# Shared products moved behind the prefix sums, the experts' second halves copied by ScalarE, the last gates batched on VectorE

### What does this kernel compute?

```
h = layernorm(x) * (1 + ca) + sa                      # x: 4 x 256 x 256, f32
x = x + ga * attention(h)                             # window of 128, relu squared
h = layernorm(x) * (1 + cb) + sb
xn = rmsnorm(h) * norm_w                              # 1024 tokens of 256
scores = softmax(xn @ gate_w.T); take the top 4 of 32 experts, weights normed
buf[e, pos] = xn[token]                               # up to 256 slots an expert
g, u = split(buf @ w13);  eo = (silu(g) * u) @ w2     # 128 inner columns
routed[token] += eo[slot] * weight
shared = (silu(xn @ sh_gate) * (xn @ sh_up)) @ sh_down
out = x + gb * (h + routed + shared)
```

### What was edited?

On TensorE the inverse spread and the first shared down product move behind the prefix sums of the batch that follows them. The two halves of an expert's result go to two banks instead of one; VectorE copies the first half, ScalarE the second, and GpSimd waits for both. In the tail VectorE adds up three tiles instead of four and TensorE five instead of four, the last plane is loaded in another order of batches, every gate is multiplied on VectorE, some for two tiles at once, and there are five stores instead of eight.

```
-SCALED = (0, 2, 4, 6)
-SUMMED = (1, 3, 5, 7)
+SCALED = (5, 6, 7)
+SUMMED = (0, 1, 2, 3, 4)
+LAST_ORDER = (3, 2, 0, 1)
@@ SyncE
-                    for b in range(B):
+                    for b in LAST_ORDER:
                         sp.dma_start(contrib[:, k, NT * b:NT * b + NT, :], contrib_rows[k, b]).then_inc(last_loaded[b], 16)
...
-            for b in range(B):
-                sp.wait_ge(sum_gated, b + 1)
-                sp.dma_start(out_tiles[SUMMED[b]], res[:, SUMMED[b], :]).then_inc(stored, 16)
-                sp.wait_ge(acc_gated, b + 1)
-                sp.dma_start(out_tiles[SCALED[b]], res[:, SCALED[b], :]).then_inc(stored, 16)
-            sp.wait_ge(stored, 16 * TILES)
+            for i, (first, n) in enumerate(((6, 2), (5, 1), (4, 1), (0, 2), (2, 2))):
+                sp.wait_ge(out_ready, i + 1)
+                sp.dma_start(out_tiles[first:first + n].rearrange("n p d -> p n d"), res[:, first:first + n, :]).then_inc(stored, 16)
+            sp.wait_ge(stored, 16 * 5)
@@ TensorE
             shared_up(0)
-            spread_inverse(0)
             prefix(2)
             earlier_of(2)
+            spread_inverse(0)
             shared_up(1)
             tp_xn(3)
             logits_of(3)
-            spread_inverse(2)
-            shared_down(0)
             prefix(3)
             earlier_of(3)
             pe.wait_ge(earlier_ready, B)
             pe.matmul(counts_out, ones[:, :], earlier[:, B % 2, :], start=True, stop=True).then_inc(counts_mm, 1)
+            shared_down(0)
+            spread_inverse(2)
             shared_down(1)
@@ down
                 wait(pe, eo_ready, e - 1)
+                wait(pe, second_ready, e - 1)
 
                 def half(h):
-                    return pe.matmul(two((b_v, b_o)[u % 2])[:, h, :], act[:, u % 2, h * P:(h + 1) * P],
+                    return pe.matmul(((b_v, b_o), (b_sim, b_rt))[h][u % 2][:, 0:D], act[:, u % 2, h * P:(h + 1) * P],
                                      w2_sb[:, e, :], start=True, stop=True)
@@ TensorE, tail
-            for i, n in enumerate(SUMMED):
-                pe.matmul((b_q, b_k, b_v, b_o)[i][:, 0:D], ident[:, :], res[:, n, :], start=True, stop=False)
+            for o, first, n in ((b_q, 0, 2), (b_k, 2, 2), (b_v, 4, 1)):
+                pe.matmul(two(o)[:, 0:n, :], ident[:, :], res[:, first:first + n, :], start=True, stop=False)
...
+            for k in range(TOPK - 1):
+                pe.wait_ge(plane_loaded[k], 16)
+                for n in SUMMED:
+                    pe.matmul(total(n), diag[n][:, k, :], contrib[:, k, n, :], start=False, stop=False)
+            for n in (4, 0, 1, 2, 3):
+                pe.wait_ge(last_loaded[n // NT], 16)
+                pe.matmul(total(n), diag[n][:, TOPK - 1, :], contrib[:, TOPK - 1, n, :],
+                          start=False, stop=(n != 0 and n != 2)).then_inc(sum_mm, 1)
@@ VectorE, eo_evac
-                dve.tensor_copy(eo[:, u % XRING, :, :], two((b_v, b_o)[u % 2])).then_inc(eo_ready, 1)
+                dve.tensor_copy(eo[:, u % XRING, 0, :], (b_v, b_o)[u % 2][:, 0:D]).then_inc(eo_ready, 1)
@@ VectorE, tail
+            def gate(first, n, src):
+                dve.tensor_tensor(res[:, first:first + n, :], src, modB[:, first // NT, 3, None, :].to_broadcast([P, n, D]),
+                                  ALU.mult).then_inc(out_ready, 1)
+
+            add_plane(TOPK - 1, 1)
+            add_plane(TOPK - 1, 2)
+            dve.wait_ge(acc_step, len(SCALED) * (TOPK - 1) + 2)
+            gate(6, 2, res[:, 6:8, :])
+            add_plane(TOPK - 1, 0)
+            dve.wait_ge(acc_step, len(SCALED) * TOPK)
+            gate(5, 1, res[:, 5:6, :])
+            dve.wait_ge(sum_mm, 1)
+            gate(4, 1, two(b_v)[:, 0:1, :])
+            dve.wait_ge(sum_mm, 3)
+            gate(0, 2, two(b_q))
+            dve.wait_ge(sum_mm, 5)
+            gate(2, 2, two(b_k))
@@ ScalarE, experts: new, between silu(e) and xT_evac(e + 2)
+            def second_evac(e, u):
+
+                act_e.wait_ge(eo_mm, e + 1)
+                act_e.wait_ge(back_ready, e + 1)
+                act_e.activation(eo[:, u % XRING, 1, :], (b_sim, b_rt)[u % 2][:, 0:D], ACT.Copy).then_inc(second_ready, 1)
...
+                    if u:
+                        second_evac(e - 1, u - 1)
@@ GpSimd
                     pool.wait_ge(eo_ready, e + 1)
                     pool.wait_ge(back_ready, e + 1)
+                    pool.wait_ge(second_ready, e + 1)
...
-            for b in range(B):
-                pool.wait_ge(acc_step, len(SCALED) * (TOPK - 1) + b + 1)
-                pool.tensor_tensor(res[:, SCALED[b], :], res[:, SCALED[b], :], modB[:, b, 3, :], ALU.mult).then_inc(acc_gated, 1)
```

More of the change, by code:

```diff
@@ L182, in adaln_block @@
         diag = [xnT[:, :, :, :].rearrange("p b k t -> p (b k t)")[:, i * TOPK * P:(i + 1) * TOPK * P] for i in range(B)]
-        diag = [d.rearrange("p (k m) -> p k m", k=TOPK) for d in diag]
+        diag = [d.rearrange("p (k m) -> p k m", k=TOPK) for d in diag + [h_tok[:, 0:2, :].rearrange("p n d -> p (n d)")]]
         zeros = xin[:, :, :, :].rearrange("p r h n -> p (r h n)")
@@ L246, in adaln_block @@
             "xT_mm", "xT_ready", "gu_mm", "silu_done", "act_ready", "eo_mm", "eo_ready", "match_step", "back_ready")]
+        second_ready = sem("second_ready")
         returned = [sem(f"returned{r}") for r in range(XRING)]
@@ L253, in adaln_block @@
         last_loaded = [sem(f"last_loaded{b}") for b in range(B)]
-        acc_step, sum_mm, sum_gated, acc_gated = sem("acc_step"), sem("sum_mm"), sem("sum_gated"), sem("acc_gated")
+        acc_step, sum_mm, out_ready = sem("acc_step"), sem("sum_mm"), sem("out_ready")
         stored = sem("stored")
@@ L709, in _ @@
             pe.wait_ge(base_ready, B)
+            pe.matmul(b_rt[:, 0:D], ident[:, :], rows[:, 0, 0:D], start=True, stop=True)
             pe.wait_ge(count_ready, 4)
@@ L741, in _, with total @@
             pe.wait_ge(eo_ready, E)
-            for i, n in enumerate(SUMMED):
-                pe.matmul((b_q, b_k, b_v, b_o)[i][:, 0:D], ident[:, :], res[:, n, :], start=True, stop=False)
+            pe.wait_ge(second_ready, E)
+            def total(n):
+                return two((b_q, b_k, b_v)[n // NT])[:, n % NT, :]
+            for o, first, n in ((b_q, 0, 2), (b_k, 2, 2), (b_v, 4, 1)):
+                pe.matmul(two(o)[:, 0:n, :], ident[:, :], res[:, first:first + n, :], start=True, stop=False)
             for i in range(SPIN):
@@ L895, in ungate @@
                 js = slice(NT * b, NT * b + NT)
-                dve.wait_ge(inverse_spread, b + 1)
+                dve.wait_ge(inverse_spread, 2 * (b // 2) + 2)
                 dve.wait_ge(centred_done, NT * b + NT)
@@ L1207, in diagonals @@
                 act_e.wait_ge(wts_ready, 1)
-                act_e.wait_ge(sh_mm, i + 1)
+                if i < B:
+                    act_e.wait_ge(sh_mm, i + 1)
+                else:
+                    act_e.wait_ge(base_ready, 1)
                 for k in range(TOPK):
@@ L1221, in _ @@
             shared_silu(3)
-            for i in range(1, B):
+            for i in range(1, len(SUMMED)):
                 diagonals(i)
@@ L1239, in experts @@
             def experts(t):
+                first = isinstance(t, int) and t == 0
                 last = isinstance(t, int) and t == TRIPS - 1
@@ L1243, in experts @@
                     silu(e, u)
+                    if u:
+                        second_evac(e - 1, u - 1)
+                    elif not first:
+                        second_evac(e - 1, UNROLL - 1)
                     if not (last and u + AHEAD >= UNROLL):
@@ L1247, in _ @@
             expert_trips(act_e, experts)
+            second_evac(E - 1, UNROLL - 1)
         @block.gpsimd
```

### What does the profiler show before the change?

How to read it: one execution, slowest core, us unless ns; L and a number is a source line. 1 busy time by engine, 2 the same in 40 slices (tenths; PEclk the granted TensorE clock), 3 DMA queues, 4 the chain that set the end, 5 groups by cost and what they waited for, 6 DMA issues and landing times.

```text
span 185.8 us, 3485 instructions
## 1 busy us (share of the span) xinstructions
PE 151.2 (81%) x898; PEld 125.4 (67%) x898; DVE 111.4 (60%) x370; ACT 66.9 (36%) x151; POOL 85.1 (46%) x104
## 2 busy tenths in 40 slices
PE   7998887888868569982399999999999899696800
PEld 5456776777656457861389989999999789484600
DVE  6246697297998580861115567666687778524740
ACT  4234327235341440791134434454554455000000
POOL 7100000007877787475004757777877765720230
PEclk9999999999999985999569999999999999999995
DMA  5999699999999999952789965755545431299460
GB/s 160 396 376 424 228 381 415 425 385 352 379 374 380 368 309 366 384 183 96 232 221 273 319 215 154 237 154 150 166 151 155 134 126 61 82 366 398 175 227 0
DMA packets 31276, 48.21 MB, mean 259 GB/s; under 512 B 3935, under 2 KB 26245, under 8 KB 29840
## 3 DMA queue, kind: packets, MB, share of 16 engines
q1 hardware_dynamic: 26896, 37.72, 59.9%
q0 software_dynamic: 3792, 8.53, 12.3%
q10 hardware_dynamic: 560, 1.59, 2.3%
HBM read 29.59 MB, written 20.20 MB: 268 GB/s over the span
## 4 chain that ended last, share of the span: by engine, by line
PE 55%; DMA 16%; DVE 8%; issue 7%; ACT 4%; POOL 3%; SPq 1%; POOLq 1%; DVEq 0%; ACTq 0%
PE bank L689 18%; PE bank L700 10%; PE bank L674 6%; DMA contrib<-sb_eo,sb_back_i 5%; DMA sb_modB<-mod_rows 4%; DMA sb_weights<-contrib 3%; POOL slots L1287 2%; PE bank L554 2%; PE bank L547 2%; PE bank L476 2%; DMA mod_rows<-sb_mod 2%; PE bank L517 2%; DMA sb_xin<-slots 1%; DMA slots<-sb_rows,sb_slot_i 1%; PE bank L755 1%
## 5 line engine op out<-in xcount | busy, mean ns | idle before, releaser
L1375 POOL DMA_INDIRECT contrib<-sb_eo,sb_back_i x47 | 45.7, 973 | 31.2 <-DVE sb_back_i L1029 18.8
L1287 POOL DMA_INDIRECT slots<-sb_rows,sb_slot_i x32 | 32.5, 1015 | 49.1 <-issue 46.2
L689 PE MATMUL bank<-sb_xT,sb_weights 128*128 128x128 f32 (+3 forms) x256 | 39.6, 299 | 0.9 <-DVE sb_act L1034 0.5
L689 PEld LDWEIGHTS bank<-sb_xT,sb_weights 128*128 128x128 f32 x256 | 35.1, 195 | 2.2 <-issue 2.0
L1229 ACT ACTIVATE sb_xT<-bank 128x512 f32<-128x512 f32 x32 | 19.1, 597 | 25.4 <-PE bank L674 25.4
L700 PE MATMUL bank<-sb_weights,sb_act 128*128 128x256 f32 x94 | 25.9, 383 | 0.7 <-DVE sb_act L1034 0.6
L1034 DVE TENSOR_TENSOR sb_act<-sb_g_act,bank 128x256 f32<-128x256 f32 x32 | 13.5, 421 | 18.9 <-ACT sb_g_act L1234 18.0
L1039 DVE COPY sb_eo<-bank 128x512 f32<-128x512 f32 x32 | 21.8, 680 | 0.0
L674 PE MATMUL bank<-sb_ident,sb_xin 128*128 128x128 f32 x94 | 16.3, 287 | 6.4 <-DMA sb_xin<-slots 6.4
L674 PEld LDWEIGHTS bank<-sb_ident,sb_xin 128*128 128x128 f32 x94 | 13.0, 149 | 9.7 <-issue 6.8
L1234 ACT ACTIVATE sb_g_act<-bank 128x256 f32<-128x256 f32 x32 | 12.3, 384 | 17.5 <-PE bank L689 16.7
(11 more groups left out here) (151 smaller groups left out, 234.3 us busy)
## 6 DMA issues: line engine op xcount, KB each, us to landing
slots<-sb_xin SPq DMA_DIRECT2D x8, 1056.0 KB, 11.5
sb_weights<-in_L_ffn_w_dram SPq DMA_DIRECT2D x32, 256.0 KB, 5.3
sb_xin<-slots SPq DMA_DIRECT2D x16, 264.0 KB, 3.7
sb_weights<-in_L_ffn_w_dram SPq DMA_DIRECT2D x32, 128.0 KB, 6.0
sb_weights<-contrib SPq DMA_DIRECT2D x3, 1024.0 KB, 5.8
sb_xin<-slots SPq DMA_DIRECT2D x16, 132.0 KB, 2.3
sb_modB<-mod_rows SPq DMA_DIRECT2D x4, 512.0 KB, 13.3
sb_res<-in_L_attn_x_dram SPq DMA_DIRECT2D x4, 256.0 KB, 8.9
```

The lines of the kernel that those rows point to most:

```text
L689: mm = pe.matmul(two((b_q, b_k)[u % 2])[:, i, 0:width], w13_sb[:, e, k, i * I:(i + 1) * I], xT[:, u % 2, k, 0:width], start=(k == 0), stop ...
L1287: pool.indirect_dma_start(slots_dram, bass.IndirectOffsetOnAxis(ap=slot_i[:, j, k:k + 1], axis=0), rows[:, j, :], None, bounds_check=E * C ...
L1375: pool.indirect_dma_start(contrib_dram, bass.IndirectOffsetOnAxis(ap=back_i[:, r, h:h + 1], axis=0), eo[:, r, h, :], None, bounds_check=la ...
```

### How fast was the old version?

| | |
|---|---|
| time, median of 3 runs | 188.82 us (188.15 to 188.9) |
| profiled execution | 187.6 us, span 185.8 us |
| busy share of the span | PE 81%, DVE 60%, ACT 36%, POOL 46% |
| PE clock granted, 40 slices of the span | 9999999999999985999569999999999999999995 |
| experts, by the timeline | first transposes start at 91.14 us, last down product ends at 160.05 us |
| chain that ended last, by engine | PE 55%, DMA 16%, DVE 8%, issue 7%, ACT 4%, POOL 3% |

### What was predicted before the run?

TensorE and GpSimd were taken to bound the last batch's sends, TensorE the expert loop. 188.8 - 2.6 (routing) - 0.3 (last results), with no gain in the tail, gave 185.9 us; 185.8 was taken, range 184.2 to 187.5.

### What happened to the run time?

Change in run time: -4.6%.

The changed kernel takes 179.78 us (179.35 to 180.29, four runs) against 188.54 us for the kernel before: a ratio of 0.9537, 95% interval 0.9502 to 0.9571, or 8.8 us. The forecast was 185.8 us, 184.2 to 187.5.

What follows compares the result with a forecast made beforehand.

Steps and rivals of the forecast that it cites:

- the tail's term of the sum: Tail: TensorE's added 0.9 us stands against gates leaving GpSimd, fewer VectorE adds and five stores for eight; taken as no gain.
- TensorE's additional tile: Tail: TensorE takes five tiles for four; two of 0.46 us each are added behind the third plane's landing, 0.9 us.
- The last store: Tail: starts perhaps 0.2 us earlier but carries two tiles, taken as no gain.
- Routing: Last batch's sends: prefix sums put ahead bring slots over 3 us earlier; GpSimd starts at 74.17 instead of 76.75, 2.6 us gained.
- Clock: Start of the experts: the slow clock, 0.5 to 0.6 of full speed, probably stays, as TensorE still idles ahead of them.
- The second halves: Expert loop: VectorE's copy shrinks from 680 to some 420 ns, ScalarE adds about 390 ns; last results ready 0.26 us earlier, 0.3 us.
- the way to slower: Expert loop and tail: ScalarE's extra copy costs 3 us in all, TensorE's tail 1 us, giving 190 us; slower had chance 0.05.

### Why was the prediction right in direction and wrong in size?

**The main cause was missed: GpSimd's closing drain.** When GpSimd has issued its last instruction, it runs a DRAIN that ends 6.5 to 6.6 us behind the last tensor product or wait, and in no trace did the program end before it. Before the change GpSimd did the last gate product, so its drain ended at 185.6 us of the span, although all stores had landed at 181.1. The change takes the gates from GpSimd, whose drain then runs from 165.6 to 172.2 us under the tail, and the span ends 0.4 us behind the landing instead of 4.7. That is 4.3 us of the 7.4 by which the spans of the two profiled executions differ; of the 8.8 us between the medians, 1.5 stand in no trace. With only those four products moved to VectorE in the old kernel, the median time fell from 189.3 to 185.5 us (ratio 0.9838, 0.9746 to 0.9930) and the span ended 0.4 us behind the landing, though the stores landed 0.3 us later than before. With one idle wait given to GpSimd in the changed kernel, on the last of all gates, 4.6 us lay between landing and end; with the wait on the first gate, 2.1.

**The step that failed** is the tail's term of the sum, with the end of the program in it. The prediction let the end follow the last store, counted the gates' leaving GpSimd only as work that VectorE takes on, and set the whole tail at no gain. In the two traces tail and end gave 0.7 + 4.3 = 5.0 us. It was there to be read in the profile before: DMA and GB/s fall to 0 in the last slice of the span, the last engine had finished its gate at 179.05 us of 185.8, the stores had landed at 181.1, and the chain of waits ended in GpSimd's queue at 178.29 us, on the line of the block's end. Nobody asked what fills the 4.7 us behind the landing.

**The tail's own work was undervalued.** It is 0.7 us shorter from the third plane to the landing, where the prediction had nothing: 8.3 us before, 7.6 to 7.9 in the four traces with the new tail. The prediction put TensorE's additional tile at 0.9 us behind the third plane. It came (3.72 us became 4.58) but cost nothing at the end: TensorE's last product ends at 174.93 us (173.04 + 1.89) and VectorE's batched gates go on until 175.7. The last store, forecast to start 0.2 us earlier, starts 1.1 us earlier counted from the third plane, and its two tiles take 0.4 us of that back. Beside GpSimd's products two of VectorE's adds had taken 0.83 and 0.82 us; with GpSimd silent one takes 0.48, in the changed kernel and also in the old one with only the gates moved. The Trainium skill, page "Advanced Engine Details and Errata", section "VectorE Performance Modes", says that VectorE's second port into SBUF is shared with GpSimd, so that GpSimd's instructions and those of VectorE that use both ports block each other. This case's rows agree with a hindrance of VectorE, 0.83 against 0.48 us; that the port is its cause is not shown by a run here.

**Routing: right mechanism; in the two traces 0.7 us too much by the start of the experts.** The prediction said that TensorE held the last batch's prefix sums back behind shared work, that GpSimd could use only part of the 3 us won, and took 2.6 us. The prefix sums came at 69.55 instead of 73.49 us, and GpSimd's pause fell from 2.88 to 0.30 us, which is the 2.6. GpSimd's stream itself ran 0.3 us later in that execution, and reading back the experts' rows took 0.3 us more, so the experts started 1.9 us earlier. But single executions scatter by more than that: the experts start at 91.1 to 92.8 us in the three traces with the old order and at 88.8 to 90.8 in the five with the new one, 2.3 us apart by their means. So the runs don't show the 2.6 to be wrong.

**Clock: half right.** The prediction let the slow clock at the start of the experts stay, because TensorE still idles ahead of them. In the profiled execution of the changed kernel it stayed, until 94.0 us. In a second trace of the same kernel it did not, and neither in the old kernel with only the new order of TensorE's work. There the shared products ran at 1.2 GHz up to 81.8 us and kept TensorE busy until 87.6, the experts ran at 2.4 GHz from their first transposes, and the loop took 66.9 instead of 68.9 us. The new order with both effects, 1.7 us by the start of the experts and 2.0 in the loop, moved the whole from 189.3 to 184.5 us, of which 1.2 us stand in no trace. What decides between the two courses stays open. The pause ahead of the experts does not do it alone: in the changed kernel with GpSimd held to the last gate TensorE paused for only 1.7 us and the experts still began at 1.2 GHz, while after a pause of 1.85 us they began at 2.4. What the traces do show is that in the three with a fast start the clock had been low until 81.7 us or later, and in the five with a slow start it had risen by 78.2 and fell again before the experts began.

**The second halves: right on the copies, no gain shown.** VectorE's copy fell from 680 to 415 ns (estimate 420), ScalarE took one of 384 ns, and neither became the limit. The last results leave 0.2 us earlier, against 0.3 forecast. But the loop itself takes as long as before or longer: 67.2 us against 66.9 where both began at the full clock, so that ScalarE's work may push TensorE by up to 0.3 us in all, a tenth of the 3 us that the way to slower named. The 0.2 us by which the loop is shorter between the two profiled executions is therefore no effect of the halves. Done alone the split gave a ratio of 0.9945 (0.9895 to 0.9995).

### What carries over to other kernels?

Look at what lies between the last landing and the end of the span, engine by engine, closing instructions included: GpSimd, whose drain was the long one here, should do its last work early, and never the last small product. In a queue that is worked in order, put what others wait for ahead of filler; and where a freed engine feeds one that is nearly saturated, count only the pause of that one. TensorE's clock at the start of a heavy stretch was worth about 2 us here, but an early start of the experts behind the filler did not secure it: read it in more than one trace before a gain is put down to it.

### What did the runs show of the hardware that was not expected?

- GpSimd's DRAIN at the end of the program took 7313 ns where it began together with a tensor product of 0.72 us (178.3 and 174.7 us, two kernels), 6607 ns where the indirect sends were its last work, and 6528 ns behind a bare wait. With the product's own time taken off, it is 6.5 to 6.6 us each time. The rows of the others end with their own last work or shortly behind it: VectorE's, from 176.7 us, 0.1 us behind its last product. SyncE's took 13 ns, ScalarE's 0.4 us. The Trainium skill, page "VectorE: DVE Perf Modes", section "The DRAIN you can't avoid", calls the DRAINs of a program's start and end about 12 ns each, constant, on all five engines. SyncE's agrees; GpSimd's doesn't, and the measurement decides. Whether GpSimd's is as long in a program without indirect sends was not tried.
- Where the sends came last, the drain began well after them: the last send was issued at 160.31 us and the drain at 165.6, though the program has no wait there. What it waits for in between was not tried.
- Which of the two courses of TensorE's clock an execution takes moved the expert loop by 2 us (66.9 against 68.9 us), with the same instructions on TensorE in the loop. The changed kernel took the one course in one traced execution and the other in the next (68.7 and 67.2 us).
